# Max and weighting of the second graph layer in one VectorE operation read from PSUM

### What is the reference?

```
def _layer(x, A, W, b, g, be, m, v, relu):
    x = einsum('btvc,co->btvo', x, W)
    x = einsum('uv,btvo->btuo', A, x)
    x = (x + b - m) * (g * rsqrt(v + EPS)) + be
    if relu:
        x = relu(x)
    return x
# widths 3 -> 128 -> 128 -> 64; 2048 frames of 75 vertices; no relu after the third layer
```

### What does the change do?

The scale of the second layer's batch norm goes into W1 (`w1s`). The relu with its shift c becomes max(y, -c) followed by + c: `weigh` takes max(y, -c) times the weight straight from PSUM in one VectorE operation, and the missing c times the sum of weights goes through W2 once (`lift`) into the third layer's shift. ScalarE does both halves of the first relu. GpSimd's weighting goes. `g_low_part(k)` moves from three steps ahead of the vertex sum to one ahead, and some VectorE pieces of the tower move by one step. The packed weights gain a part of 256 columns ahead of the first transfer's end.

```
-GCN_PARTS = [..., ("bn2", 5 * C), ("bias_row", 1), ...
+GCN_PARTS = [..., ("bn2", 5 * C), ("bn1_row", 2 * C1), ("bias_row", 1), ...
...
-        bn_e = sb("bn_e", [P, C1 + 1 + C])
+        bn_e = sb("bn_e", [P, C1 + 1 + C + C1])
...
 TensorE beside(s):
+                if s == 2:
+                    pe.wait_ge(w2_ready, 1)
+                    pe.matmul(ps[:, 6, 0:2 * C], lift, w2s[:].rearrange("p a c -> p (a c)"),
+                              start=True, stop=True).then_inc(lift_summed, 1)
                 if s == 3:
                     pe.wait_ge(tail_loaded, 16)
-                    pe.wait_ge(w2_ready, 1)
+                    pe.wait_ge(lift_added, 1)
                     pe.wait_ge(gx_part2, LOOP + 2)
                     last_layer(0, 6, range(HT))
...
 ScalarE tile:
                         h1_relu(at + s + 2, s % 2)
-                        if steps and s + 2 >= 4:
-                            h1_relu_rest(at + s + 2, s % 2)
+                        h1_relu_rest(at + s + 2, s % 2)
                     if not steps or s + 1 < steps:
                         g_copy(at + s + 1, (s + 1) % 2)
                     if steps and s:
                         beside(s - 1)
-                    h2_relu(at + s, s % 2)
...
 GpSimd:
-                    pool.tensor_tensor(split(h2w[:, s % 2, :], SF), split(h2[:, s % 2, :], SF),
-                                       mean_a[:]...to_broadcast([P, SF, V]), ALU.mult)
...
 VectorE:
+            dve.tensor_scalar(bn_e[:, C1 + 1 + C:], g("bn1_row")[:, C1:2 * C1], 1e-5, None, ALU.add)
...
+            def weigh(k, par):
+                dve.wait_ge(h2_summed, k + 1)
+                dve.wait_ge(h2w_free, k + 1)
+                dve.scalar_tensor_tensor(out=split(h2w[:, par, :], 2), in0=h2_ps, scalar=floor_1[:, 0:1],
+                                         in1=mean_half...to_broadcast([P, 2, HALF]),
+                                         op0=ALU.max, op1=ALU.mult).then_inc(h2_ready, 1)
...
 VectorE tile:
                 for s in range(steps or STEPS):
-                    if not steps:
-                        h1_relu(at + s + 4, s % 2)
-                    if s + 1 == steps:
-                        weigh_last(at + s, s % 2)
+                    if not steps or s + 1 < steps:
+                        g_low_part(at + s + 1, (s + 1) % 2)
+                    weigh(at + s, s % 2)
                     vertex_sum(at + s, s % 2, col)
-                    if not steps or s + 3 < steps:
-                        g_low_part(at + s + 3, (s + 3) % 2)
                     if s == 0:
                         gx_left_parts(i + 1)
                     if steps:
                         beside(s)
...
 VectorE beside(s): normalise(0, 2) s == 4 -> 5, skip(0) 9 -> 10, normalise(0) 15 -> 16,
                    normalise(0, 2) 23 -> 24; h_tokens, gate_y, add_mixer, add_mlp, rotate unchanged
```

More of the change, by code:

```diff
@@ L89, in offsets @@
     return out, at
-GCN_PARTS = [("at", V), ("w0", C1), ("bn0", 5 * C1), ("bn1", 5), ("bn2", 5 * C), ("bias_row", 1), ("part", 3),
+GCN_PARTS = [("at", V), ("w0", C1), ("bn0", 5 * C1), ("bn1", 5), ("bn2", 5 * C), ("bn1_row", 2 * C1), ("bias_row", 1), ("part", 3),
              ("a", V), ("mean_v", P), ("mix", 2 * 2 * V), ("w1", C1), ("w2", C), ("ident", P)]
@@ L158, in program @@
         w0_p = sb("w0_p", [XR, 2, C1], BF16)
-        w0_t = sb("w0_t", [XR, 2, C1])
         at = 2 * BLOCKS * C1
         h1 = buf_1[0:BR, 0:at].rearrange("v (b k c) -> v b k c", b=2, c=C1)
-        h2, h2w = (buf_1[:, at + n * 4 * HALF:at + (n + 1) * 4 * HALF].rearrange("p (b n) -> p b n", b=2)
-                   for n in range(2))
+        h2w = buf_1[:, at + 4 * HALF:at + 8 * HALF].rearrange("p (b n) -> p b n", b=2)
+        w1s, lift = buf_1[:, at:at + C1], buf_1[:, at + C1:at + C1 + P]
+        w0_t = buf_1[0:XR, at + C1 + P:at + 3 * C1 + P].rearrange("p (n c) -> p n c", n=2)
+        mean_half = buf_1[:, at + 4 * C1:at + 4 * C1 + HALF]
         sums = buf_1[:, at + 8 * HALF:at + 8 * HALF + SUMS]
@@ L175, in program @@
         w2m = sb("w2m", [P, 2])
-        bn_e = sb("bn_e", [P, C1 + 1 + C])
-        bn_t = sb("bn_t", [P, 2, C1 + 1 + C])
+        bn_e = sb("bn_e", [P, C1 + 1 + C + C1])
+        bn_t = sb("bn_t", [P, 2, C1 + 1 + C + C1])
+        floor_1 = sb("floor_1", [P, 1])
+        mean_sum = sb("mean_sum", [P, 1])
         h_tok = sb("h_tok", [P, TILES, C])
@@ L239, in program @@
         inverse_ready, guess_ready = sem("inverse_ready"), sem("guess_ready")
-        w0_ready, w1g_high, w1g_low, bn1_ready, w2_ready = (
-            sem("w0_ready"), sem("w1g_high"), sem("w1g_low"), sem("bn1_ready"), sem("w2_ready"))
+        w0_ready, w1g_high, w1g_low, w2_ready = (
+            sem("w0_ready"), sem("w1g_high"), sem("w1g_low"), sem("w2_ready"))
         g_high = sem("g_high")
@@ L246, in program @@
         h2_summed, h2_ready = sem("h2_summed"), sem("h2_ready")
-        h2_free, h2w_free = sem("h2_free"), sem("h2w_free")
+        h2w_free = sem("h2w_free")
+        w1_scaled, lift_summed, lift_added = sem("w1_scaled"), sem("lift_summed"), sem("lift_added")
         h_summed = sem("h_summed")
@@ L797, in h1_relu_rest @@
                                ACT.Relu).then_inc(h1_ready[1], 1)
[L799 to L803, removed]
             guesses = [0]
@@ L813, in _ @@
             rsqrt_guess(bn_t[:, 0, :])
-            act.wait_ge(gcn_rest_loaded, 16)
-            act.activation(w1g_h[:], g("w1"), ACT.Copy).then_inc(w1g_high, 1)
             h1_relu(0, 0)
+            h1_relu_rest(0, 0)
+            act.wait_ge(w1_scaled, 1)
+            act.activation(w1g_h[:], w1s, ACT.Copy).then_inc(w1g_high, 1)
             g_copy(0, 0)
             h1_relu(1, 1)
-            act.wait_ge(bn1_ready, 1)
+            h1_relu_rest(1, 1)
             def tile(i, steps):
@@ L1111, in _ @@
             dve.tensor_scalar(bn_e[:, C1:C1 + 1], bn1[:, 1:2], 1e-5, None, ALU.add)
-            link(dve.tensor_scalar(bn_e[:, C1 + 1:], bn2[:, C:2 * C], 1e-5, None, ALU.add))
+            dve.tensor_scalar(bn_e[:, C1 + 1 + C:], g("bn1_row")[:, C1:2 * C1], 1e-5, None, ALU.add)
+            link(dve.tensor_scalar(bn_e[:, C1 + 1:C1 + 1 + C], bn2[:, C:2 * C], 1e-5, None, ALU.add))
             guesses = [0]
@@ L1130, in _ @@
             rsqrt(bn_e[:], bn_t, False)
-            s0, s1, s2 = bn_t[0:XR, 1, 0:C1], bn_t[:, 1, C1:C1 + 1], bn_t[:, 1, C1 + 1:]
+            s0, s1, s2 = bn_t[0:XR, 1, 0:C1], bn_t[:, 1, C1:C1 + 1], bn_t[:, 1, C1 + 1:C1 + 1 + C]
+            s1_row = bn_t[:, 1, C1 + 1 + C:]
             def bn_shift(s, c, bn, n):
@@ L1157, in _ @@
             dve.tensor_copy(mean_a[:], ps[:, 0, 0:V]).then_inc(mean_ready, 1)
-            bn_shift(s1, c1[:], bn1, 1).then_inc(bn1_ready, 1)
+            link(dve.tensor_tensor(s1_row, s1_row, g("bn1_row")[:, 0:C1], ALU.mult))
             dve.wait_ge(gcn_rest_loaded, 16)
+            dve.tensor_tensor(w1s, g("w1"), s1_row, ALU.mult).then_inc(w1_scaled, 1)
+            link(bn_shift(s1, c1[:], bn1, 1))
+            dve.wait_ge(mean_ready, 1)
+            link(dve.tensor_reduce(mean_sum[:], mean_a[:], AX.X, ALU.add))
+            link(dve.tensor_copy(split(mean_half, SF // 2), mean_a[:].rearrange("p (a v) -> p a v", a=1)
+                                 .to_broadcast([P, SF // 2, V])))
+            link(dve.tensor_scalar(floor_1[:], c1[:], -1.0, None, ALU.mult))
+            link(dve.tensor_tensor(lift, c1[:, 0:1].to_broadcast([P, P]), mean_sum[:, 0:1].to_broadcast([P, P]),
+                                   ALU.mult))
             dve.wait_ge(w1g_high, 1)
-            dve.tensor_tensor(w1g_l[:], g("w1"), w1g_h[:].bitcast(F32), ALU.subtract).then_inc(w1g_low, 1)
+            dve.tensor_tensor(w1g_l[:], w1s, w1g_h[:].bitcast(F32), ALU.subtract).then_inc(w1g_low, 1)
+            dve.nop().then_inc(h2_ready, 1)
             dve.nop().then_inc(h2w_free, 2)
@@ L1170, in g_low_part, with vertex_sum @@
                                       ALU.subtract).then_inc(g_ready, 1)
[L1172 to L1177, removed]
-                dve.wait_ge(h2_ready, k + 2)
[L1180 to L1186, removed]
+            def weigh(k, par):
+                dve.wait_ge(h2_summed, k + 1)
+                dve.wait_ge(h2w_free, k + 1)
+                dve.scalar_tensor_tensor(out=split(h2w[:, par, :], 2), in0=h2_ps, scalar=floor_1[:, 0:1],
+                                         in1=mean_half.rearrange("p (a v) -> p a v", a=1).to_broadcast([P, 2, HALF]),
+                                         op0=ALU.max, op1=ALU.mult).then_inc(h2_ready, 1)
+            def vertex_sum(k, par, col):
+                dve.wait_ge(h2_ready, k + 2)
                 dve.tensor_reduce(sums[:, col], split(h2w[:, par, :], SF), AX.X, ALU.add).then_inc(h2w_free, 1)
[L1189 to L1192, removed]
+            g_low_part(0, 0)
             def tile(i, steps):
@@ L1335, in beside @@
                     dve.wait_ge(tail_loaded, 16)
-                    link(dve.tensor_tensor(c2_b[:], c2[:, 0, :], w("fc2_b"), ALU.add))
```

(16 more changed lines are left out.)

### What did one profiled run look like?

One profiled execution on the slowest core, in us unless ns is written; L12 is line 12 of the kernel. 1 busy time (PEld: TensorE's weight loads), 2 busy tenths in 40 slices (PEclk: granted clock), 3 DMA queues, 4 the chain that ended last, 5 costly groups with the idle time before them and its releaser, 6 DMA issues.

```text
span 969.0 us, 18105 instructions
## 1 busy us (share of the span) xinstructions
PE 908.0 (94%) x6596; PEld 793.5 (82%) x6596; DVE 676.1 (70%) x1112; ACT 584.3 (60%) x940; POOL 350.2 (36%) x183
## 2 busy tenths in 40 slices
PE   5999999999999999999999999899999768679997
PEld 3888888899888888988888899788787536458997
DVE  4677777777777777777777777867575753666766
ACT  2566666666666666666666667686766445544332
POOL 2344444444444444444444444333434500000000
PEclk8899999999999999999999999999999968979999
DMA  4100000000000000000000000000000000000000
GB/s 163 56 8 20 20 9 11 20 18 7 14 20 14 5 20 20 13 7 20 20 9 11 20 18 9 13 16 7 20 1 11 1 1 1 1 1 2 6 6 12
DMA packets 25179, 15.72 MB, mean 16 GB/s; under 512 B 22210, under 2 KB 23860, under 8 KB 24890
## 3 DMA queue, kind: packets, MB, share of 16 engines
q1 hardware_dynamic: 25146, 15.29, 6.2%
HBM read 11.91 MB, written 3.38 MB: 16 GB/s over the span
## 4 chain that ended last, share of the span: by engine, by line
PE 81%; DVE 10%; ACT 4%; issue 3%; DMA 1%; DVEq 0%; POOL 0%; SPq 0%; ACTq 0%
PE ps L359 39%; PE ps L348 10%; PE ps L368 7%; PE ps L370 7%; PE ps L369 7%; PE ps L725 2%; PE ps L713 1%; DVE buf L1449 1%; PE ps L576 1%; DVE n_tok L1559 1%; PE ps L714 1%; PE ps L340 1%; DVE buf_r L1169 1%; PE ps L486 1%; PE ps L617 1%
## 5 line engine op out<-in xcount | busy, mean ns | idle before, releaser
L1051 POOL TENSOR_TENSOR buf<-buf,mean_a 128x900 f32<-128x900 f32 x170 | 331.8, 1952 | 423.8 <-ACT buf L802 420.4
L359 PE MATMUL ps<-gcn_sb,buf 113*128 113x150 f32 x2736 | 403.4, 300 | 4.5 <-DVE buf_r L1169 3.6
L359 PEld LDWEIGHTS ps<-gcn_sb,buf 113*128 113x128 f32 x2736 | 364.6, 191 | 17.5 <-DVE buf_r L1169 4.3
L1169 DVE TENSOR_TENSOR buf_r<-ps,buf_r 128x450 fp32r<-128x450 f32 x342 | 212.9, 625 | 119.0 <-ACT buf_r L786 104.7
L786 ACT ACTIVATE buf_r<-ps 128x450 fp32r<-128x450 f32 x342 | 187.0, 548 | 132.5 <-PE ps L359 132.5
L802 ACT ACTIVATE buf<-ps,c,bn_t 128x900 f32<-128x900 f32 x171 | 188.4, 1101 | 108.6 <-PE ps L370 108.4
L1187 DVE TENSOR_REDUCE buf<-buf 128x900 f32 (+1 forms) x171 | 184.5, 1079 | 2.5 <-POOL buf L1051 2.2
L1174 DVE TENSOR_SCALAR buf<-ps 113x512 f32<-113x512 f32 x140 | 96.6, 690 | 90.8 <-PE ps L348 90.8
L368 PE MATMUL ps<-buf_r,w1g_h 128*128 128x450 f32 x342 | 144.4, 422 | 1.3 <-ACT buf L802 1.3
L348 PEld LDWEIGHTS ps<-w_b,buf_g 21*113 21x113 bf16 x1368 | 88.4, 127 | 56.8 <-issue 53.8
L370 PE MATMUL ps<-buf_r,w1g_l 128*128 128x450 f32 x342 | 125.5, 367 | 0.0
(11 more groups left out here) (187 smaller groups left out, 625.8 us busy)
## 6 DMA issues: line engine op xcount, KB each, us to landing
gx_rows<-gx_parts SPq DMA_DIRECT2D x22, 126.6 KB, 3.5
buf_g<-gx_rows SPq DMA_DIRECT2D x43, 63.3 KB
moe_sb<-moe SPq DMA_DIRECT2D x1, 2064.0 KB, 12.5
x_tile<-x SPq DMA_DIRECT2D x22, 84.4 KB, 3.3
buf_g<-gx_rows SPq DMA_DIRECT2D x43, 42.2 KB
tail_sb<-tail SPq DMA_DIRECT2D x1, 1269.5 KB, 7.8
buf_g<-gx_rows SPq DMA_DIRECT2D x43, 21.1 KB
gcn_sb<-gcn SPq DMA_DIRECT2D x1, 586.0 KB, 3.8
```

Of the source, the lines that this page charges most:

```text
L359: mm = pe.matmul(g_ps[:, v, at:at + 2 * V], h1[:, par, b, :], g("mix", BR)[:, b % 2 * 2 * V:(b % 2 + 1) * 2 * V], start=(k == 0), stop=(k ...
L1051: pool.tensor_tensor(split(h2w[:, s % 2, :], SF), split(h2[:, s % 2, :], SF), mean_a[:].rearrange("p (a v) -> p a v", a=1).to_broadcast([P ...
L1169: dve.tensor_tensor(gl[:, par, cols], g_ps[:, v, :], gh[:, par, cols].bitcast(F32), ALU.subtract).then_inc(g_ready, 1)
```

### What were the times without the change?

| | us |
|---|---|
| median of three runs | 970.29 |
| span of the profiled execution | 969.0 |
| TensorE matmul busy | 908.0 (94%) |
| VectorE busy | 676.1 (70%) |
| ScalarE busy | 584.3 (60%) |
| GpSimd busy | 350.2 (36%) |
| VectorE busy in 350 to 450 us (inside the loop) | 73.30 of 100 |
| VectorE busy in 650 to 750 us (written-out steps) | 64.45 of 100 |

### Did it help?

Change in run time: +4.3%.

| | before | after |
|---|---|---|
| median, us | 970.41 (969.47 to 971.22, 4 runs) | 1011.93 (1010.94 to 1013.03, 4 runs) |
| ratio to before | | 1.0429 (95% interval 1.0416 to 1.0441) |
| span of the profiled execution | 969.0 | 1009.1 |

The change made the kernel 4.3% slower, 41.5 us. First the page of after: the busy time of each engine, then the costliest groups (columns: busy us and mean ns of one, then idle time just before and what ended it).

What follows compares the result with a forecast made beforehand. TensorE was taken to set the loop's pace, with the loss in the 35 written-out steps, where VectorE's pieces hold low parts; +29 - 2 + 1.5 - 1 = +27 us, reckoned down to +25, gave 995 us, range 981 to 1008.

Steps and rivals of the forecast that it cites:

- The loop keeps its time, 4.06 us a step: 136 loop steps: VectorE's work, with a new operation of 1.15 us, totals 3.5 us, under TensorE's 4.06, so no change.
- A rotate of 0.68 us costs 1.3 us of waiting, four times: Written-out steps: a rotate awaiting TensorE holds the low part and next mix for its length plus about 0.65 us; 5 us.
- Held low parts and overfull steps cost about 29 us in all: Written-out steps: tokens to MLP sums about 13 us, three normalisations about 6, rotates 5, pieces overfilling VectorE about 5.
- The sum of +25 us: Whole kernel: +29 - 2 + 1.5 - 1 = +27 us, reckoned down to +25 because stalls partly overlap.
- VectorE's margin shrinks and its 40 us of new work hardly fit: 35 written-out steps: margin falls from about 1.7 to 0.6 us per step; 39.5 us idle against 40 us new work.
- ScalarE's relief gives back 2 us: Written-out steps: ScalarE, losing 1.10 us per step and gaining one half relu, returns 2 us.
- The start costs 1.5 us: Start: a longer first transfer and a reciprocal widened from 193 to 321 columns delay the first rows about 1.5 us.
- The end gives 1 us: After the last step: the relu's 1.10 us leaves the path, counted as 1 us saved.
- The way to the other side, 964 us: Written-out steps and ending: held low parts fit idle time, ScalarE frees some six tower steps; 964 us; chance of faster 0.07.

### Why was the prediction wrong?

The direction and the mechanism of the waits were right, the size was not: 995 us was forecast, with a range to 1008, and 1011.9 was measured. The forecast left out that matmuls behind a wait run slower. The main cause of the outcome is the order of VectorE's queue in the 35 written-out steps. There the pieces of the tower that wait for TensorE's next step stand ahead of the low part of the mix (what ScalarE's rounded copy of the mix left), which TensorE needs before it can start the next mix. With those pieces, and one preparation of the first layer's next rows, moved one step later in VectorE's queue and nothing else changed, the kernel took 969.5 us, the time of before (ratio 1.0002, interval 0.9992 to 1.0011).

Point by point:

- *The loop keeps its time, 4.06 us a step.* Right. The new operation took 1.15 us, as estimated, the step stayed at 4.06 us, and at 560 us into the run both kernels stood within 0.14 us of each other.
- *A rotate of 0.68 us costs 1.3 us of waiting, four times.* Right as a wait: TensorE idled 1.27 us before the mix, four times. But two of the mixes behind it took 4.37 and 3.98 us instead of 2.32.
- *Held low parts and overfull steps cost about 29 us in all.* As waiting this was nearly right: TensorE idled 28.7 us before its mixes in this stretch, against 3.6 before, so 25.1 more. The pieces from the tokens to the MLP sum made 11.9 us of it (13 forecast), the three normalisations 8.3 (6), the rotates 5.1 (5). But one such wait had not been priced, the one for the first layer's next rows (3.2 us of VectorE's time, a TensorE wait of 1.25).
- *The sum of +25 us.* This is the step that failed. It stopped at the waits and had no term for the matmuls behind them, so it took every one at its full-clock duration. The trace of before already showed the contrary: two mixes took 3.38 and 3.86 us instead of 2.32, each behind a wait of 1.0 us:

```profile
672.04 3.38 PE L359 MATMUL ps<-gcn_sb,buf 113*128 113x150 f32 x16 [1.03 <-DVE buf_r L1169]
...
716.92 3.86 PE L359 MATMUL ps<-gcn_sb,buf 113*128 113x150 f32 x16 [1.02 <-DVE buf_r L1169]
```

After ten of the fifteen waits of the changed kernel the mixes took 3.08 to 4.37 us. Over the written-out steps the same matmuls were busy 176.2 us instead of 160.7, 15.5 us more, at a granted clock of 0.90 instead of 0.98. Waits of 25.1 and 15.5 us of slow matmuls make 40.6, beside the 39.8 us by which the stretch grew. The sizes are measured; that the clock fell because of the waits is read from where the slow mixes stand, and the run meant to keep TensorE busy in the waits lengthened them instead.
- *VectorE's margin shrinks and its 40 us of new work hardly fit.* Half right. The sum set 35 steps of new work, 40 us, against the 39.5 us of idle time of 30 steps (60 low parts); for 30 steps the new work is 34.5. With the kernel before's order kept and 1.08 us more on VectorE in each written-out step, the kernel took 986.8 us (ratio 1.0163): the old division of work does feel such a load. But in the changed kernel with its pieces moved, VectorE carried the load at no cost. With the pieces put two steps earlier and no load added, the kernel before took 1037.9 us.
- *ScalarE's relief gives back 2 us.* It did not show: the longest step of before, 7.89 us at `fc2` (the tower's second MLP product), took 7.89 us after as well, with no wait for a low part in either. With the pieces moved, the last mix started 2.2 us earlier than before (753.80 against 755.97), so some of it may be real; its source was not separated.
- *The start costs 1.5 us.* The reciprocal did grow, from 1.37 to 2.17 us, and the first layer0 came 1.07 us later (18.79 against 17.72). But TensorE's clock then rose earlier in its work: the second mix took 3.17 us instead of 4.37, and by the third mix the delay was gone (33.46 against 33.60). Nothing in the forecast had this; it was luck that the two cancelled.
- *The end gives 1 us.* It gave none: from the last layer0 to the end it was 217.9 us before and 218.3 after. The last vertex sum came earlier, but TensorE had other work queued up there, the attention's values, and picked the sum up from behind them.
- *The way to the other side, 964 us.* It needed the held low parts to fit into idle time; VectorE did have idle time, but it lay ahead of the piece that waited, where no low part could use it.

### What carries over to other kernels?

When an operation moves to another engine and a pipeline gets shorter by a step or two, every piece that shared that queue and used to arrive late now arrives early. Check for each one whether its data exist yet, and move it by the same number of steps; here that was worth 42 us, all of the loss. Price a wait of TensorE by the matmuls behind it too: look in the trace of before for the longest waits and the durations of what follows them.

### What did the runs show of the hardware?

A wait of little over a microsecond was sometimes enough for the matmuls behind it to run at the lower clock. In the kernel before with the load added, a mix behind a wait of 1.38 us took 3.62 us; in the changed kernel one behind 1.25 us took 3.33. Others behind 2.08 or 1.27 us took the full-clock 2.32. So the price of a wait is no fixed number: per microsecond waited it was 0.6 us in the changed kernel (15.5 to 25.1) and 0.7 in the kernel before with its pieces two steps earlier (29.1 to 39.3).

GpSimd's weighting had been slowing VectorE. In the timeline of the kernel before, a scaling of 8 columns lasts until GpSimd's operation ends; in that of after the same operation, with GpSimd idle, takes 0.17 us:

```profile
667.10 1.95 POOL L1051 TENSOR_TENSOR buf<-buf,mean_a 128x900 f32<-128x900 f32 x1 [3.02 <-ACT buf L802]
667.24 1.83 DVE L1247 TENSOR_SCALAR row_a<-row_a 128x8 f32<-128x8 f32 x1
```

```profile
677.74 0.17 DVE L1234 TENSOR_SCALAR row_a<-row_a 128x8 f32<-128x8 f32 x1
```

Seven operations of the written-out steps were stretched in this way, by some 10 us together (two squares of 1.74 and 1.73 us and not 0.69, two scalings of 1.83 and not 0.17, and three others alike). The vertex sums of 1.08 us that overlap GpSimd's operation were not stretched. The Trainium skill, page "SBUF — State Buffer", section "SBUF: two separate sides", says that the port pair which VectorE and GpSimd share is an exclusive lock: a VectorE operation in a two-port mode or with two inputs in SBUF and a GpSimd operation exclude each other for a whole instruction, and the later one fully blocks. The trace agrees: 667.24 + 1.83 is 669.07, and GpSimd's operation ended at 669.05.
